# Decoder block on eight cores: new instruction order on all engines, some steps moved between engines

### What does this kernel compute?

```python
# x, ctx: (16, 128, 256)
x = layernorm(x + attn(x, w_qkv, w_swiglu, w_out))     # gated cumulative mix, then u * silu(g) @ w_out.T
x = layernorm(x + xattn(x, ctx, ...))                  # 16 heads self and 16 heads cross, fp8 rounding
x = layernorm(x + ffn(x, Wr, W1, W2, A1, B1, A2, B2))  # top 2 of 8 low-rank experts

# inside attn
w = exp(rms(k)); y = sigmoid(q) * cumsum(w * v) / (cumsum(w) + 1e-6)
# inside xattn, d = 128, 16 query heads, 8 key heads
q = ln(fp8(ln(h) / s) * s @ wq.T * w_scale)            # k, v, qx alike; kx, vx from ctx
cat = concat([softmax(q k.T) v, softmax(qx kx.T) vx])
out = fp8(cat / proj_smooth) @ wproj.T * scale
# inside ffn, for the two chosen experts
a = gelu(x @ W1 + b1 + (x @ A1[e].T) @ B1[e].T * 2); mix += p[e] * a
```

### What was edited?

The order of the 16 units and of nearly all splits stays. The step lists of all four compute engines are rewritten, and some steps change engine: the scaling of units 9, 11 and 14 goes from VectorE to ScalarE (new function `cat_scale` there), the apply of `("kx", 0, 0)` also goes to ScalarE, two front sums go to GpSimd, unit 12's sum goes to VectorE, the copies `keep_y`, one `keep_v`, one `keep_weights` and one `keep_choice` go to VectorE, and in the weight ring some chunks change places.

```diff
-CHUNKS = [("qkv", 0), ("qkv", 1), ("q", 1), ("k", 0), ("ug", 0), ("vx", 0), ("q", 0), ("ug", 1), ("kx", 0), ("out", 0), ("ug", 2), ("k",
-    1), ("ug", 3), ("out", 1), ("q", 2), ("v", 0), ("q", 3), ("v", 1), ("kx", 1), ("q", 5), ("vx", 1), ("q", 4), ("q", 6), ("proj", 1),
+CHUNKS = [("qkv", 0), ("qkv", 1), ("k", 0), ("q", 1), ("ug", 0), ("vx", 0), ("q", 0), ("ug", 1), ("kx", 0), ("ug", 2), ("out", 0), ("ug",
+    3), ("k", 1), ("out", 1), ("q", 2), ("v", 0), ("q", 3), ("v", 1), ("kx", 1), ("vx", 1), ("proj", 1), ("q", 5), ("q", 4), ("q", 6),
...
 LOWS = ... "pool":
-    [("q", 1, 0), ("v", 1, 1), ("proj", 1, 1), ("proj", 0, 1), ("proj", 1, 0), ("proj", 0, 0), ("proj", 5, 0), ("proj", 4, 0)]
+    [("q", 1, 0), ("v", 1, 1), ("proj", 1, 1), ("proj", 0, 1), ("proj", 1, 0), ("proj", 0, 0), ("proj", 2, 1), ("proj", 4, 0)]
...
-KEPT_V = {"dve": [("v", 0, 0), ("vx", 1, 1)], "act": [("vx", 0, 0), ("vx", 0, 1), ("vx", 1, 0), ("v", 1, 0), ("v", 0, 1), ("v", 1, 1)]}
-CAT_SUMS = {"dve": [2, 4, 5, 7, 8, 9, 10, 11, 13, 14, 15], "pool": [1, 0, 3, 6, 12]}
-FRONT_SUMS = {"dve": [(0, 0), (0, 1), (1, 0), (1, 1)], "pool": []}
+KEPT_V = {"dve": [("vx", 1, 1), ("v", 0, 0), ("v", 0, 1)], "act": [("vx", 0, 0), ("vx", 0, 1), ("vx", 1, 0), ("v", 1, 0), ("v", 1, 1)]}
+CAT_SUMS = {"dve": [2, 4, 5, 7, 8, 9, 10, 11, 12, 13, 14, 15], "pool": [1, 0, 3, 6]}
+FRONT_SUMS = {"dve": [(0, 0), (0, 1)], "pool": [(1, 0), (1, 1)]}
...
             def _(pe):
+                stay_busy(pe, 4, ("ctx",))
                 qkv(pe, 0, 0)
+                qkv(pe, 1, 0)
                 turn_context(pe)
-                qkv(pe, 1, 0)
...
-                stay_busy(pe, 4, ("y", 0))
+                stay_busy(pe, 2, ("y", 0))
                 cumulate_values(pe, 0)
-                stay_busy(pe, 2, ("y", 0))
                 project(pe, ("vx", 0, 0))
...
                 project(pe, ("kx", 0, 0))
+                gate_up(pe, 3)
+                gate_up(pe, 4)
                 mix_down(pe, 0)
-                gate_up(pe, 3)
                 mix_down(pe, 1)
-                gate_up(pe, 4)
+                turn_y(pe, 1)
...
+                def cat_scale(act, n):
+                    at = UNIT * ORDER[n][0]
+                    act.wait_ge(vec_step, VEC_STEPS)
+                    act.wait_ge(pv_done, n + 1)
...
+                    if n >= 2:
+                        wait_cat_sum(act, n - 2)
+                    for h in range(UNIT):
+                        done = act.activation(cy[:, n % 2, h * P:(h + 1) * P], p_pv[:, h, :], ACT.Identity,
+                                              scale=smooth_recip[:, at + h:at + h + 1])
+                    done.then_inc(cat_scaled, 1)
...
+                exp_q(act, 0)
                 keep_context(act)
-                exp_q(act, 0)
...
+                cat_scale(act, 9)
                 keep_probs(act, 10)
                 exponent(act, 12)
...
+                cat_scale(act, 11)
                 keep_probs(act, 12)
...
+                cat_scale(act, 14)
+                keep_probs(act, 15)
+                keep_mask(act, 0)
                 first(act, 0)
-                keep_mask(act, 0)
-                keep_probs(act, 15)
...
+                def keep_y(dve, t):
+                    wait_turned(dve, ("y", t))
+                    dve.tensor_copy(yt[:, t].rearrange("p c t -> p (c t)"), bank_of(("y", t))[:, 0:D]).then_inc(freed(("y", t)), 1)
```

More of the change, by code:

```diff
@@ L71 @@
-PROJECTED = [("vx", 0, 0), ("kx", 0, 0), ("q", 0, 0), ("q", 1, 0), ("k", 0, 0), ("q", 2, 0), ("vx", 0, 1), ("k", 1, 0), ("kx", 0, 1),
[2 rows of a table removed]
+CHUNKS = [("qkv", 0), ("qkv", 1), ("k", 0), ("q", 1), ("ug", 0), ("vx", 0), ("q", 0), ("ug", 1), ("kx", 0), ("ug", 2), ("out", 0), ("ug",
+    3), ("k", 1), ("out", 1), ("q", 2), ("v", 0), ("q", 3), ("v", 1), ("kx", 1), ("vx", 1), ("proj", 1), ("q", 5), ("q", 4), ("q", 6),
+    ("proj", 2), ("proj", 0), ("proj", 7), ("q", 7), ("proj", 3), ("low", 0), ("proj", 5), ("b1", 0), ("proj", 4), ("proj", 6), ("w1", 1),
+    ("w2", 0), ("w1", 0), ("w2", 1), ("a2", 0)]
@@ L788, in _ @@
-                project(pe, ("v", 0, 0))
+                turn_heads(pe, ("q", 2, 0))
                 project(pe, ("k", 0, 1))
-                turn_heads(pe, ("k", 1, 0))
-                turn_heads(pe, ("q", 2, 0))
                 project(pe, ("q", 0, 1))
                 score(pe, 1)
+                turn_heads(pe, ("k", 1, 0))
+                project(pe, ("vx", 1, 1))
                 project(pe, ("vx", 1, 0))
+                turn_probs(pe, 0)
+                turn_heads(pe, ("k", 0, 1))
@@ L814, in _ @@
                 project(pe, ("q", 5, 0))
                 project(pe, ("v", 0, 1))
+                turn_probs(pe, 2)
                 score(pe, 4)
+                turn_heads(pe, ("q", 4, 0))
                 project(pe, ("q", 3, 1))
-                turn_heads(pe, ("q", 4, 0))
+                weigh(pe, 2)
+                turn_heads(pe, ("q", 1, 1))
+                turn_heads(pe, ("k", 1, 1))
                 project(pe, ("q", 6, 0))
+                project(pe, ("v", 1, 1))
                 turn_probs(pe, 3)
-                turn_heads(pe, ("q", 1, 1))
@@ L822, in _ @@
-                weigh(pe, 2)
                 score(pe, 5)
-                project(pe, ("v", 1, 1))
+                turn_probs(pe, 4)
                 weigh(pe, 3)
+                project(pe, ("q", 5, 1))
+                turn_heads(pe, ("q", 2, 1))
+                weigh(pe, 4)
                 turn_heads(pe, ("q", 5, 0))
-                turn_probs(pe, 4)
                 score(pe, 6)
-                turn_heads(pe, ("k", 1, 1))
-                project(pe, ("q", 5, 1))
-                weigh(pe, 4)
@@ L832, in _ @@
-                turn_heads(pe, ("q", 2, 1))
+                project(pe, ("q", 4, 1))
+                project(pe, ("kx", 1, 1))
+                turn_heads(pe, ("q", 6, 0))
+                score(pe, 7)
                 turn_probs(pe, 5)
-                project(pe, ("q", 4, 1))
-                score(pe, 7)
-                turn_heads(pe, ("q", 6, 0))
-                project(pe, ("kx", 1, 1))
+                turn_probs(pe, 6)
+                project(pe, ("q", 7, 0))
                 weigh(pe, 5)
-                project(pe, ("q", 7, 0))
@@ L840, in _ @@
-                turn_probs(pe, 6)
+                turn_heads(pe, ("q", 3, 1))
                 score(pe, 8)
                 project_out(pe, 0)
-                turn_heads(pe, ("q", 3, 1))
+                project_out(pe, 1)
                 turn_probs(pe, 7)
-                project_out(pe, 1)
+                project_out(pe, 2)
+                weigh(pe, 6)
                 score(pe, 9)
-                weigh(pe, 6)
-                project_out(pe, 2)
                 project_out(pe, 3)
+                turn_heads(pe, ("q", 7, 0))
@@ L850, in _ @@
+                weigh(pe, 7)
+                project(pe, ("q", 6, 1))
+                score(pe, 10)
                 turn_probs(pe, 8)
-                weigh(pe, 7)
-                score(pe, 10)
-                turn_heads(pe, ("q", 7, 0))
-                project(pe, ("q", 6, 1))
+                project(pe, ("q", 7, 1))
                 turn_heads(pe, ("q", 4, 1))
-                project_out(pe, 4)
                 weigh(pe, 8)
@@ L859, in _ @@
                 turn_probs(pe, 9)
-                project(pe, ("q", 7, 1))
+                project_out(pe, 4)
                 project_out(pe, 5)
+                weigh(pe, 9)
                 turn_heads(pe, ("q", 5, 1))
-                weigh(pe, 9)
+                turn_probs(pe, 10)
                 score(pe, 12)
+                turn_heads(pe, ("kx", 1, 1))
                 project_out(pe, 6)
-                turn_probs(pe, 10)
-                turn_heads(pe, ("kx", 1, 1))
                 project_out(pe, 7)
                 turn_probs(pe, 11)
+                score(pe, 13)
                 weigh(pe, 10)
-                score(pe, 13)
+                project_out(pe, 8)
                 turn_heads(pe, ("q", 6, 1))
@@ L874, in _ @@
                 turn_probs(pe, 12)
-                project_out(pe, 8)
                 score(pe, 14)
                 project_out(pe, 9)
+                weigh(pe, 12)
                 turn_probs(pe, 13)
-                weigh(pe, 12)
                 project_out(pe, 10)
@@ L900, in _ @@
                 change(pe, 1)
-                down(pe, 0)
                 plain(pe, 2)
                 turn_weights(pe, 0)
+                down(pe, 0)
+                base(pe, 2)
+                plain(pe, 3)
                 down(pe, 1)
-                base(pe, 2)
+                base(pe, 3)
                 project_out(pe, 14)
                 change(pe, 2)
-                plain(pe, 3)
-                base(pe, 3)
+                change(pe, 3)
+                expert_out(pe, 0)
+                down(pe, 2)
+                project_out(pe, 15)
                 plain(pe, 4)
-                down(pe, 2)
-                change(pe, 3)
+                plain(pe, 5)
```

(200 more changed lines are left out.)

374 lines of the change are left out of this document (169 added, 205 removed), and 11 rows, old and new, of tables (PROJECTED, TURNS).

### What does the profiler show before the change?

How to read it: one execution, slowest core, us unless ns; L and a number is a source line. 1 busy time by engine, 2 the same in 40 slices (tenths; PEclk the granted TensorE clock), 3 DMA queues, 4 the chain that set the end, 5 groups by cost and what they waited for, 6 DMA issues and landing times.

```text
span 185.9 us, 3811 instructions; the slowest of 8 cores (183.2 to 185.9 us)
## 1 busy us (share of the span) xinstructions
PE 172.8 (93%) x1088; PEld 145.9 (78%) x1088; DVE 150.6 (81%) x446; ACT 131.1 (71%) x384; POOL 89.8 (48%) x128
## 2 busy tenths in 40 slices
PE   5697999999998999979999999999979999999990
PEld 5364889998765768858887998799868799999870
DVE  0028677979999899999999999999999888786373
ACT  4162947569999899999999989998548433343320
POOL 3222062104653689969889956572250533414311
PEclk9999998889999999999999999999999999999999
DMA  6899997220039999200000898000000000000000
GB/s 137 268 301 311 331 358 220 115 89 4 0 78 289 308 349 349 102 0 0 4 0 0 245 253 335 22 4 0 0 0 7 0 0 4 0 2 4 0 28 28
DMA packets 6355, 21.12 MB, mean 114 GB/s; under 512 B 704, under 2 KB 1088, under 8 KB 6336
## 3 DMA queue, kind: packets, MB, share of 16 engines
q1 hardware_dynamic: 6336, 20.89, 35.3%
HBM read 20.62 MB, written 0.26 MB: 112 GB/s over the span
## 4 chain that ended last, share of the span: by engine, by line
PE 58%; ACT 10%; DMA 9%; DVE 8%; issue 8%; POOL 3%; SPq 2%; POOLq 0%; DVEq 0%; ACTq 0%
PE region L546 9%; PE region L574 7%; DMA raw<-in_vx 6%; PE turn L355 6%; PE p_last L624 4%; PE region L558 4%; PE region L668 4%; PE cum L590 4%; ACT qn L1056 3%; PE cum L574 3%; ACT probs L1074 3%; PE p_last L574 3%; PE cum L606 3%; DMA raw<-in_kx 3%; PE region L682 2%
## 5 line engine op out<-in xcount | busy, mean ns | idle before, releaser
L1339 POOL TENSOR_TENSOR head_rstd<-head_rstd,half_neg 128x4 f32<-128x4 f32 x24 | 25.7, 1071 | 2.0
L1074 ACT ACTIVATE probs<-cum,negmax 128x128 f32<-128x128 f32 x64 | 24.1, 466 | 2.6 <-DVE negmax L1654 2.6
L1351 POOL TENSOR_TENSOR probs<-probs,precip 128x512 f32<-128x512 f32 x16 | 17.4, 1089 | 13.4 <-DVE precip L1659 13.4
L1056 ACT ACTIVATE qn<-region,head_shift,head_rstd 128x128 f32<-128x128 f32 x52 | 20.3, 546 | 0.6 <-DVE head_shift L1616 0.5
L1074 ACT ACTIVATION_READ_ACCUMULATOR probs<-cum,negmax 128x1 f32 x64 | 18.3, 305 | 0.0
L546 PEld LDWEIGHTS region<-yt,raw 128*128 128x128 f32 x128 | 17.3, 209 | 0.8 <-DMA raw<-in_ug 0.2
L546 PE MATMUL region<-yt,raw 128*128 128x128 f32 x128 | 17.6, 294 | 0.0
L1373 POOL TENSOR_TENSOR part<-act,weight 128x128 f32<-128x128 f32 x16 | 7.8, 494 | 18.4 <-ACT weight L1100 7.5
L1338 POOL TENSOR_SCALAR head_rstd<-head_stats 128x4 f32<-128x4 f32 x24 | 7.9, 329 | 15.7 <-DVE head_stats L1608 15.7
L355 PE MATMUL turn<-ident,qn 128*128 128x128 f32 x96 | 14.4, 274 | 0.0
L1112 ACT ACTIVATE act<-region,vec 128x128 f32<-128x128 f32 x16 | 5.9, 368 | 11.1 <-PE region L675 6.9
(11 more groups left out here) (230 smaller groups left out, 549.0 us busy)
## 6 DMA issues: line engine op xcount, KB each, us to landing
raw<-in_q SPq DMA_DIRECT2D x8, 512.0 KB, 8.6
raw<-in_proj SPq DMA_DIRECT2D x8, 512.0 KB, 11.2
raw<-in_ug SPq DMA_DIRECT2D x4, 512.0 KB, 15.4
raw<-in_w SPq DMA_DIRECT2D x4, 512.0 KB, 11.0
raw<-in_k SPq DMA_DIRECT2D x2, 512.0 KB, 13.6
raw<-in_vx SPq DMA_DIRECT2D x2, 512.0 KB, 9.8
raw<-in_kx SPq DMA_DIRECT2D x2, 512.0 KB, 9.7
raw<-in_out SPq DMA_DIRECT2D x2, 512.0 KB, 16.8
```

The source lines that it names most:

```text
L1056: done = act.activation(qn[:, NORM[item] % QN_RING, h, :], heads[:, h, :], ACT.Identity, bias=head_shift[:, n, h:h + 1], scale=head_rstd[: ...
L1074: done = act.activation(probs[:, n % 2, h, :], p_score[:, h, :], ACT.Exp, bias=negmax[:, n % 2, h:h + 1], accum_out=psums[:, n % 2, h:h + 1])
L1339: pool.tensor_tensor(rstd, rstd, half_neg[:, 0:UNIT], ALU.pow).then_inc(rooted, 1)
L1351: pool.tensor_tensor(probs[:, n % 2], probs[:, n % 2], precip[:, n % 2, :].unsqueeze(2).to_broadcast([P, UNIT, P]), ALU.mult).then_inc(p_n ...
```

### What were the times without the change?

| | value |
|---|---|
| three times, us | 207.73, 203.05, 185.84 |
| time of the profiled execution, us | 187.61 |
| its span on the slowest core, us | 185.9 |
| spans of the 8 cores, us | 183.2 to 185.9 |
| PE busy, us (share) | 172.8 (93%) |
| DVE busy, us (share) | 150.6 (81%) |
| ACT busy, us (share) | 131.1 (71%) |
| POOL busy, us (share) | 89.8 (48%) |
| DMA bytes read | 20.62 MB |

### What was expected?

With matmuls unchanged, only waits and engine handovers could move, mainly VectorE's stretch from 92 to 146 us. About 1.3 us plus perhaps 1 us gained, 0.8 us back, gave -1.5 us: 185.2 us, within 182.2 and 189.0 us.

### Faster or slower?

Run time went up by 2.0%.

The changed kernel took 189.91 us (median of 6 runs, 188.89 to 190.67) beside 186.06 us for the kernel before. The ratio is 1.0203, with a 95% interval from 1.0164 to 1.0241. On another chip it was 1.0251 [1.0211, 1.029]. In all comparisons, runs in which the cores of one die stood at a clearly lower granted clock (195 to 209 us, whatever the kernel) are left out, and so is a run over 1.5% above the fastest of the same kernel.

The account below looks back on a forecast made before the run.

Parts of the forecast that it names:

- The strongest way to the other side: Scaling pieces and reordered lists delay exponents on ScalarE, busy before 120 us: 5 us of waits, 192 us; slower by over 2%: 0.17.
- VectorE relieved, 1.5 us in sum: Between 92 and 146 us: about 1.3 us less on VectorE, perhaps 1 more from an earlier GpSimd split, 0.8 back.
- 0.8 us for new collisions: Counted back against the gain: scalings take 1.5 us longer from weigh to rounding, and lists newly collide.
- From 146 to 178 us nothing to gain: Late stretch with TensorE busy 31.71 of 32 us, which should not shrink.
- At the start nothing gained: Start of the kernel: the chain runs over the first vx chunk, landing near 16.2 us and keeping its queue place.

### Why was the prediction wrong?

The prediction was 185.2 us, within 182.2 to 189.0 us, and most likely no change by over 2%. The kernel took 189.91 us, 1.0203 of the kernel before [1.0164, 1.0241]: slower beyond the noise, outside the range, and where a gain of 1.5 us was forecast, 3.9 us were lost.

**The main cause.** The change moved weight chunks in the one queue of loads, and one of them, the projection weights q 5 (0.5 MB), came too late. It went out behind two others, vx 1 and proj 1, and landed at 58.1 to 63.3 us instead of 54.7 to 58.8. ScalarE, which takes its list in order, stood for it up to 3.0 us, on some cores and not on others, and the time is that of the slowest core. With only this order put back, the changed kernel took 1.0019 [0.998, 1.0059] of the kernel before (1.0047 if three slower runs of it are counted in). A second chunk, proj 4 of the output projection, was moved behind a load that waits for a buffer, and four cores stood 1.6 to 1.8 us for it near 107 us. With both orders put back the changed kernel took 0.9875 [0.9804, 0.9945]. The kernel before with only the two queue changes put in took 1.0177 [1.0116, 1.0239], and there no core waited for proj 4. The new lists have a share in the rest: they ask for proj 4 earlier against the attention units, and for q 4 right behind q 5.

**The step that failed: no term for the moved loads.** The prediction followed one chunk of the queue, vx 0, found that it keeps its place, and gave every other moved chunk nothing, without a reason. The runs put that term at 3.2%, 1.0203 against 0.9875, of which the order of q 5 alone is 1.6 to 1.8%. That chunk was read rightly; the sum should have gone through every chunk that moved, from its old to its new landing, and beside it the moment at which its split asks for it. The trace before had what was needed, here of its slowest core (a stretch with its length, busy us of PE, PEld, DVE, ACT and POOL, granted clock, DMA share and GB/s; and a split):

```profile
60.00:70.00 10.00, 10.00 (x51) 7.06 (x50) 9.29 (x24) 9.48 (x31) 7.69 (x10) 1.00 1.01 322
```

```profile
61.12 1.33 ACT L327 ACTIVATE split_early_high<-raw,fold 128x512 fp32r<-128x512 f32 x2
```

From 60 to 70 us the 16 DMA engines were busy all the time, at 322 GB/s, so by an estimate two chunks of 0.5 MB put ahead of q 5 delay it by 1.05 MB / 322 GB/s, about 3 us. ScalarE began the split of q 5 at 61.1 us on this core, 2.3 us after the load had landed, and 1.9 to 4.5 us after it over the eight cores. A delay of 3 us uses up that slack on some cores and not on others, and the slowest core sets the time.

**The strongest way to the other side** was named as held-up exponents, 5 us and 192 us, through ScalarE's longer pieces of scaling and the reordered lists. The exponent of unit 1 was held up, but behind a split that waited for a load, and near 60 us, not by the scaling in the late stretch. The direction came true for another reason, and that it came near is luck.

**VectorE relieved, 1.5 us in sum: a gain came, larger than forecast, and its mechanism is not shown.** From the score of unit 9 to that of unit 15 the changed kernel took 27.5 to 27.8 us on all cores, against 30.8 us, and from unit 9 to the end 3.4 to 3.8 us less. The scaling on ScalarE cost 4 x 0.380 = 1.5 us instead of the 2.2 us that came from the nearest row, so that it is 0.8 us longer than on VectorE and not 1.5. The sum moved to VectorE cost 0.42 instead of 0.7 us; the trace before already had eleven such sums on VectorE at 0.44 us each. VectorE was about as busy as before from 120 to 146 us, 24.73 us against 24.83, while TensorE was busier, 25.42 us against 24.83. What the three moves alone give of the 3 us, and what the new order of the lists gives, was not tried.

**0.8 us for new collisions: too small, and of another kind.** Between units 2 and 3, seven of eight cores lost 1.8 to 2.2 us, because two low splits of VectorE met 128x512 operations of GpSimd and took 1.59 to 1.71 us instead of 0.74. It is the new lists that let them meet: the kernel before with only the late loads put in has no such split on any core. How often they meet differs from run to run: seven cores here, four with the same kernel on another chip, one with both orders put back. What decides that, and how much it costs by itself, was not measured. The new lists also made two steps longer on every core, by 1.4 us from unit 1 to 2 and by 1.3 us from unit 8 to 9, even with both orders put back.

**From 146 to 178 us nothing to gain:** held. TensorE was busy 31.52 of 32 us there.

**At the start nothing gained, since the chain runs over the first vx chunk:** that chunk is no longer in the chain of waits, which now runs over an out chunk until 31.2 us. The first score came at 52.7 to 54.0 us, against 53.1 to 55.0 us. Whether that small lead is the change's is open, as the granted clock was 0.81 for 4.9 to 15.1 us between 25 and 41 us in the kernel before and 1.00 in the changed one.

### What carries over to other kernels?

When a change reorders a queue of loads that the engines drink from in order, list for every moved load the landing time and the moment at which the first engine asks for it, and price each that comes late; averages of busy time do not show it. Look at every core: the time is the largest of eight, so a wait that only some of them pay counts in full, and of two such waits repairing one can show less than it is worth. And moving a blocked step back in an in-order list helps only if what stands behind it is ready.

### What did the runs show of the hardware?

**The same load lands at different times on the cores.** q 5 went out at 52.9 to 54.2 us on the eight cores and took 5.2 us on core 5 and 9.3 us on core 1. The latest core was core 1 there, core 3 in the same kernel on another chip, and core 5 in the kernel before with the late loads.

**VectorE and GpSimd can hold each other up.** A low split on VectorE, which reads two operands from SBUF, takes 0.74 us alone. When a two-input 128x512 operation of GpSimd had begun at 77.71 us and ran 1.28 us, the split that began at 77.84 ended at 79.54, 0.55 us after it. The Trainium skill (SBUF — State Buffer, Who interferes with whom) states that a VectorE instruction with two SBUF inputs contends with a GpSimd instruction that reads SBUF, that the shared ports are an exclusive lock, and that the order of issue decides who blocks; for these 128x512 operations the trace agrees that they contend. The other long split of that core began at 73.73 us, and the GpSimd operation that it ended behind at 73.75. On the seven cores these two starts lie 0.00 to 0.02 us apart, so the trace does not settle which was first. Not every overlap costs: the split that began at 70.25 us on core 3, under a 128x4 operation of GpSimd of 70.11 to 71.14 us, took 0.74 us.

**TensorE's granted clock can fall after a short idle time, and need not.** Windows of the changed kernel on core 3 and then core 0 (granted clock is the number before the DMA share):

```profile
76.00:86.00 10.00, 7.91 (x34) 6.45 (x33) 8.56 (x22) 7.22 (x26) 6.14 (x8) 0.83 0.00 0
```

```profile
76.00:86.00 10.00, 8.39 (x51) 7.14 (x52) 9.86 (x29) 8.93 (x29) 7.05 (x8) 1.00 0.00 0
```

Core 3 had stood 0.9 us at 69.1 and 1.8 us at 78.5 us, and its clock fell to 1.2 GHz from 81.0 to 84.4 us; core 0 stood 1.8 us too and kept 2.4 GHz. The 0.9 us is not what makes the difference: core 6 stood 0.9 and 1.85 us at the same places and kept 2.4 GHz, while with both chunks put back core 1 stood only the 1.9 us and fell to 1.2 GHz from 77.9 to 81.3 us. Step 3-4 took 1.3 us more on core 3 than on core 0.
